# A graph attention kernel on one core: who issues the loads of the edge passes, and what releases them

## The chip, the cores and the metric

One core of a Trainium2 chip runs the whole program. The metric is the device time in microseconds; the median of three runs of the kernel before is 2209.21 us (2208.1 to 2209.51). Smaller is better.

## The reference, cut to what matters

Two graph transformer layers over 3,125 nodes and 50,000 edges sorted by destination, and after them a gated layer of experts. The change touches only the edge part of the two graph layers:

```python
q = x @ Wq + bq;  k = x @ Wk + bk;  v = x @ Wv + bv      # 4 heads of 64
e = edge_attr @ We                                       # 194 features an edge
kj, vj = k[src] + e, v[src] + e
logits = einsum('ehc,ehc->eh', q[dst], kj) / 8
m = segment_max(logits, dst);  ex = exp(logits - m[dst])
agg = segment_sum(vj * ex, dst) / segment_sum(ex, dst)
out = agg + x @ Ws + bs
```

## The kernel before, in words

**Tiles.** The edges are cut into 392 tiles of 128, the nodes into windows of 64. A slot is one tile seen against one window that it touches; there are 440 slots. Ten slots make a group, and a group is worked on as five pairs: pair p takes slot p (i = 0) and slot 5 + p (i = 1) together. `edge_pass` runs once for each of the two layers and has 44 groups, so 44 stages with work of a new group, and one more to finish. A stage u does the first half of the work of group u and the second half of group u - 1, pair by pair. Buffers have two parities, `par`, for even and odd groups. The loop `stages` writes the first three and the last two stages out and rolls the others, two to a turn.

**One pair.** SP loads the edge features `ft` (L216 to L220: it first reads the tile's number from `slots` into a register, L203, then issues one transfer; two of them to a pair). GpSimd gathers the k and v rows of the edges' sources out of `kv_table` into `work`, two indirect transfers of 128 rows of 2 KB to a pair (L872). TensorE multiplies features by `We` (L902, eight matmuls of 128x256) and picks queries by a one-hot matrix (L914, L917). VectorE adds e to both halves of the row (`join`, L1040), multiplies keys by queries (`product`, L1051) and reduces to logits (L1058). When a group's five pairs are done, the logits are turned (L937), scanned for segment maxima (L1068, L1072), turned back (L945, once a stage, from stage 1 on) and subtracted (L1081). In the next stage ScalarE takes the exponential (L1020), and weighs the value half of each row by it (`weigh`, L982, eight instructions to a pair); the result goes into the same row of `work`, over the keys. TensorE sums each window (L929) and ScalarE copies the sums to `res` (L992), which SP stores into `partials` (L833).

**What a row of `work` holds.** 264 numbers at the front for the weighed values and the exponentials, and from column KAT = 8 on the 512 gathered numbers, keys then values, so that the keys lie under the weighed values. A gather for group u, pair p, can start when TensorE has summed pair p of group u - 2 (`s_sum`, L869).

**Order on SP.** In stage u, SP waits for the last join of group u - 1 (L838), then issues for group u + 1: the copy of ten index columns (`index`, L214), two transfers with the node numbers of the edges in their windows, spread over 64 partitions each (`rows_of_nodes`, L209, into `drow`), and ten feature loads; then five stores of `res`, two of group u - 2 and three of group u - 1. GpSimd waits for the index copy before its first gather of a group (L865). VectorE turns `drow` into the one-hot matrix `hotT` at pair 2 of the stage before it is used (`turned_hot`, L1097), between its product of pair 2 and its join of pair 3, and builds the sums' matrix `seg` at pair 3 (L1090).

**Order on TensorE in step p of stage u.** Feature products two pairs ahead, queries one pair ahead, sums of pair p - 1 of group u - 1. A feature product waits for its own load and for the join two pairs before it, whose PSUM it overwrites.

Of the kernel before, what the change touches and what calls it, by code (L numbers as in the profile page):

```python
# [20 lines left out]
P = 128  # L21
N, D, H, C = 3125, 256, 4, 64
# [3 lines left out]
T = 392  # L26
EDGES = T * P
WIN = P // 2
# [3 lines left out]
G = 10  # L32
PAIRS = G // 2
# [3 lines left out]
HW = C + 1  # L37
ROW = H * HW + H
MAXAT = H * HW
KAT, VAT = 8, 8 + D  # L40
SLOT = VAT + D
NULL = S * WIN
CH, CR = 4, T // 4
# [14 lines left out]
BF16 = mybir.dt.bfloat16  # L58
I32 = mybir.dt.int32
U32 = mybir.dt.uint32  # L60
ds = bass.ds
# [18 lines left out]
def wait_alone(eng, sem, value, passed):  # L80


    eng.wait_ge(sem, value)
    eng.sem_inc(passed, 1)  # L84


def kernel_program(nc, a):
    with ExitStack() as ctx:
# [8 lines left out]
        k = {"ident": keep("ident", [P, P]), "tri": keep("tri", [P, P]), "ones": keep("ones", [P, P]),  # L97
             "rows": keep("rows", [P, NB], U32),
             "chain_rows": keep("chain_rows", [CR, 2, CH], I32), "chain_starts": keep("chain_starts", [CR, CH]),
             "chain_same": keep("chain_same", [P, T]), "chain_new": keep("chain_new", [H, 2, T]),  # L100
             "last": keep("last", [CR, CH, ROW])}
        s_last = [ctx.enter_context(nc.semaphore(f"lastRows{i}")) for i in range(2)]
        s_later = [ctx.enter_context(nc.semaphore(f"laterBlocks{i}")) for i in range(2)]
# [70 lines left out]
class EdgeLoads:  # L174
# [22 lines left out]
    def column(self, u, i, p):  # L197
        return u * G + i * PAIRS + p

    def tile_of(self, sp, u, i, p):  # L200
        col = self.column(u, i, p)
        col = slice(col, col + 1) if isinstance(u, int) else ds(col, 1)
        return sp.value_load(self.k["slots"][0:1, 0, col], min_val=0, max_val=T - 1)  # L203

    def rows_of_nodes(self, sp, u, par):
        for i in range(2):
            lo = self.column(u, i, 0)
            rows = self.tables["local"][lo:lo + PAIRS] if isinstance(u, int) else self.tables["local"][ds(lo, PAIRS)]
            sp.dma_start(self.drow[i * WIN:(i + 1) * WIN, par], rows[None].to_broadcast([WIN, PAIRS, P])  # L209
                         ).then_inc(self.s_dr[par], 16)  # L210

    def index(self, sp, u, par):
        col = slice(u * G, (u + 1) * G) if isinstance(u, int) else ds(u * G, G)
        sp.dma_start(self.si[:, par], self.k["src_col"][:, col]).then_inc(self.s_index[par], 16)  # L214

    def features(self, sp, u, par, p):  # L216
        for i in range(2):
            t = self.tile_of(sp, u, i, p)
# [537 lines left out]
def edge_pass(nc, a, tables, k, layer, loads, s_last):  # L756
# [5 lines left out]
    with ExitStack() as ctx:  # L762
        nm = f"e{layer}_"
        sb = lambda name, shape, dt=F32: ctx.enter_context(nc.sbuf_tensor(nm + name, shape, dt))
        sem = semaphores(nc, ctx, nm)
# [5 lines left out]
        s_w, s_index, s_dr, s_ft = loads.s_w, loads.s_index, loads.s_dr, loads.s_ft  # L771
        hotT = sb("hotT", [P, 2, PAIRS, P])
        q_odd = sb("q_odd", [P, PAIRS, D])
        work = sb("work", [P, 2, 2, PAIRS, SLOT])
        prod = sb("prod", [P, 2, 2, D])
        lg, mT = sb("lg", [P, 2, H, G]), sb("mT", [4 * G, 2, P])
        diff = sb("diff", [P, H, G])
# [3 lines left out]
            sem(n) for n in ("e", "q", "eInSbuf", "prod", "logits", "turned", "scan", "maxT", "diff",  # L781
                             "expw", "seg", "hotT", "weighted", "sums", "res", "maxBack", "maxcol"))
        s_tpassed, s_ppassed, s_apassed, s_odd = sem("tpassed"), sem("ppassed"), sem("apassed"), sem("oddQueries")
        s_g = [[sem(f"gathered{i}_{p}") for p in range(PAIRS)] for i in range(2)]
        s_st = [sem(f"stored{i}") for i in range(2)]
        block = ctx.enter_context(nc.Block())
# [12 lines left out]
        def is_last(u):  # L799
            return isinstance(u, int) and u == HALVES - 1  # L800

        def early(u, n):

            return isinstance(u, int) and u < n
# [8 lines left out]
            return u * G + i * PAIRS + p  # L813

        def all_slots(par):
            return work[:, par].rearrange("e i p x -> e (i p) x")

        def window_of(eng, u, i, p):
            col = column(u, i, p)
# [3 lines left out]
        def group(ap, u):  # L823
            return ap[:, u * G:(u + 1) * G] if isinstance(u, int) else ap[:, ds(u * G, G)]

        @block.sync
        def _(sp):
            def store(u, par, p):

                sp.wait_ge(s_res, u * PAIRS + (p + 1))  # L830
                lo = u * (G * WIN) + 2 * p * WIN
                rows = tables["part"][lo:lo + P] if isinstance(u, int) else tables["part"][ds(lo, P)]
                sp.dma_start(rows, res[:, par, p]).then_inc(s_st[par], 16)  # L833

            def stage(u, par, half2, has_a, has_c):
                if has_c:

                    sp.wait_ge(s_ee, u * PAIRS)  # L838
                if has_a and not is_last(u):
                    load_next(u, par)  # L840
                if has_c and not early(u, 2):
                    for p in range(PAIRS - 2, PAIRS):
                        store(u - 2, par, p)
                if has_c:
                    for p in range(PAIRS - 2):
                        store(u - 1, 1 - par, p)

            def load_next(u, par):
                loads.index(sp, u + 1, 1 - par)
                loads.rows_of_nodes(sp, u + 1, 1 - par)  # L850
                for p in range(PAIRS):
                    loads.features(sp, u + 1, 1 - par, p)

            stages(sp, stage)
            for p in range(PAIRS - 2, PAIRS):
                store(HALVES - 1, 1, p)
            for i in range(2):
                sp.wait_ge(s_st[i], 16 * PAIRS * (HALVES // 2))

        @block.gpsimd  # L860
        def _(pool):
            def stage(u, par, half2, has_a, has_c):
                if not has_a:
                    return
                wait_alone(pool, s_index[par], half2 * 16 + 16, s_ppassed)  # L865
                for p in range(PAIRS):
                    if not early(u, 2):

                        wait_alone(pool, s_sum, u * PAIRS + (p + 1 - 2 * PAIRS), s_ppassed)  # L869
                    for i in range(2):  # L870
                        g = i * PAIRS + p
                        nc.gpsimd.indirect_dma_start(work[:, par, i, p, KAT:SLOT], None, tables["kv"],  # L872
                                                     bass.IndirectOffsetOnAxis(si[:, par, g:g + 1], 0),
                                                     bounds_check=NP - 1, oob_is_err=False
                                                     ).then_inc(s_g[par][p], 16)

            def last_rows(c):

                until = min(HALVES - 1, (CR * (c + 1) - 1 + NW - 1) // G)
                for i in range(2):  # L880
                    wait_alone(pool, s_st[i], 16 * PAIRS * len(range(i, until + 1, 2)), s_ppassed)
                nc.gpsimd.indirect_dma_start(
                    k["last"][:, c], None, tables["part"][0:(until + 1) * G * WIN],
                    bass.IndirectOffsetOnAxis(k["chain_rows"][:, 0, c:c + 1].bitcast(U32), 0)).then_inc(s_last, 16)

            stages(pool, stage)
            for c in range(CH - 1):
                last_rows(c)

        @block.tensor  # L890
        def _(te):
# [41 lines left out]

# [42 lines left out]
        def _(act):  # L976
            def weigh(par, p):

                for i in range(2):
                    row = work[:, par, i, p]  # L980
                    for h in range(H):
                        mul = nc.scalar.activation(row[:, h * HW:h * HW + C], row[:, VAT + h * C:VAT + (h + 1) * C],  # L982
                                                   ACT.Copy, scale=row[:, h * HW + C:(h + 1) * HW])
                mul.then_inc(s_wv, 1)

# [48 lines left out]
        def _(v):  # L1034
# [58 lines left out]

            def turned_hot(u, par, use):

                v.wait_ge(s_dr[par], use * 32)
                nc.vector.tensor_scalar(hotT[:, par], drow[:, par], k["own_n"][:, 0:1], None, ALU.is_equal  # L1097
                                        ).then_inc(s_hotT, 1)

            def weigh(u, par, p):  # L1100

                for i in range(2):
                    row = work[:, par, i, p]
                    sums = row[:, 0:MAXAT].rearrange("e (h x) -> e h x", h=H)
                    mul = nc.vector.tensor_tensor(
                        sums[:, :, 0:C], row[:, VAT:SLOT].rearrange("e (h c) -> e h c", h=H),
                        sums[:, :, C:HW].to_broadcast([P, H, C]), ALU.mult)
                mul.then_inc(s_wv, 1)

# [805 lines left out]
```

## Time and profile before

| | us |
|---|---|
| median of three runs | 2209.21 |
| the profiled execution, its own time | 2207.72 |
| its span, first to last instruction | 2206.0 |
| TensorE, busy | 1932.2 (88%) |
| VectorE, busy | 1580.0 (72%) |
| ScalarE, busy | 1343.8 (61%) |
| GpSimd, busy | 1191.2 (54%) |
| mean granted TensorE clock | 0.947 of full speed |

The profiled execution lies 1.5 us under the median, and 1.7 us of it lie outside the span. The edge passes fill the time from about 138 to 888 us and from about 1042 to 1788 us of the span; before, between and after them stand the node blocks, the chain pass over the partial sums, and the experts. Engine times are shares of the whole span, and say little of one stage; DMA queues are not engines and have no busy time in this table. In a timeline a row merges neighbouring instructions of one kind, and the brackets hold the idle time of the engine before it and what ended it.

### The profile page before, as it was taken

The numbers are of one execution on the slowest core, as the hardware profiler recorded it, in microseconds if no ns is written. First come the engines' busy times: TensorE is split into PE (matmuls) and PEld (weight loads), VectorE is DVE, ScalarE is ACT, GpSimd is POOL, SyncE is SP. The second block draws the span as 40 slices with busy tenths as digits, with TensorE's granted clock in tenths as the row PEclk, the third lists the DMA queues.
The fourth block names the chain that finished last, engine by engine and source line by source line (L and its number), as shares of the span: only waits on it lengthen the run. The fifth ranks groups of instructions, "written<-read, shape, count | busy, mean of one in ns | idle before, by whom it ended". The sixth has DMA issues, their size and how long they took to land. (4 is left out here: it accounts for less than half of the span.)

```text
span 2206.0 us, 51506 instructions
## 1 busy us (share of the span) xinstructions
PE 1932.2 (88%) x9019; PEld 1179.8 (53%) x9020; DVE 1580.0 (72%) x2649; ACT 1343.8 (61%) x4751; POOL 1191.2 (54%) x1203
## 2 busy tenths in 40 slices
PE   5889999999999999498999999999999964399896
PEld 2346655555555555244565555555555544266654
DVE  7668888888888888565888888888888866522221
ACT  1228888887888887222588888888888853121111
POOL 3255655565656556243666556566555534255554
PEclk9999999999999999699999999999999975599998
DMA  5668888888888888665888888888888858523332
GB/s 174 172 195 251 256 255 250 249 251 246 257 249 255 250 246 252 204 193 174 259 246 252 249 254 254 253 253 257 252 251 257 246 180 279 175 44 54 52 53 32
DMA packets 344313, 470.45 MB, mean 213 GB/s; under 512 B 66427, under 2 KB 278883, under 8 KB 344262
## 3 DMA queue, kind: packets, MB, share of 16 engines
q0 software_dynamic: 85440, 230.94, 38.8%
q1 hardware_dynamic: 257982, 238.12, 34.5%
q10 hardware_dynamic: 840, 0.83, 0.1%
q8 instruction: 17, 0.28, 0.1%
q14 instruction: 34, 0.28, 0.0%
HBM read 393.44 MB, written 94.25 MB: 221 GB/s over the span
## 5 line engine op out<-in xcount | busy, mean ns | idle before, releaser
L872 POOL DMA_INDIRECT e_work<-kv_table,e_si x880 | 901.5, 1024 | 600.5 <-PE e_ps_s L929 310.5
L902 PE MATMUL e_ps_e<-e_we,e_ft 112*128 112x256 f32 x3520 | 883.7, 394 | 68.0 <-DMA e_ft<-in_ft 43.4
L982 ACT ACTIVATE e_work<-e_work 128x64 f32<-128x64 f32 x3440 | 868.1, 335 | 11.3
L902 PEld LDWEIGHTS e_ps_e<-e_we,e_ft 112*128 112x128 f32 x3520 | 638.0, 191 | 289.7 <-issue 155.2
L1040 DVE TENSOR_TENSOR e_work<-e_work,e_ps_e 128x1024 f32<-128x1024 f32 x440 | 534.0, 1214 | 47.5 <-DMA e_work<-kv_table,e_si 45.7
L1051 DVE TENSOR_TENSOR e_prod<-e_work,e_ps_q 128x512 f32<-128x512 f32 x440 | 297.9, 677 | 94.7 <-issue 93.5
L914 PE MATMUL e_ps_q<-q,e_hotT 64*128 x880 | 307.2, 429 | 15.7 <-issue 13.9
L1000 ACT COPY e_q_odd<-q 64x256 f32 x440 | 176.7, 402 | 223.8 <-issue 193.2
L917 PE MATMUL e_ps_q<-e_q_odd,e_hotT 64*128 64x256 f32 x880 | 307.5, 430 | 0.0
L1058 DVE TENSOR_REDUCE e_lg<-e_prod 128x8 f32<-128x512 f32 x440 | 299.3, 680 | 3.0
L929 PE MATMUL e_ps_s<-e_work,e_seg 128*64 128x264 f32 x1760 | 296.6, 418 | 1.7 <-issue 1.7
L914 PEld LDWEIGHTS e_ps_q<-q,e_hotT 64*128 64x128 f32 x880 | 130.0, 185 | 159.9 <-issue 159.9
L992 ACT COPY e_res<-e_ps_s 128x264 f32<-128x264 f32 x440 | 161.0, 366 | 69.6 <-PE e_ps_s L929 68.8
L929 PEld LDWEIGHTS e_ps_s<-e_work,e_seg 128*64 128x64 f32 x1760 | 89.0, 136 | 148.7 <-issue 144.0
L1844 ACT ACTIVATE x_hid<-x_ps_t 128x512 f32<-128x512 f32 x56 | 33.4, 597 | 209.5 <-PE x_ps_t L1803 209.5
L1756 POOL DMA_INDIRECT out<-x_y,x_rows x56 | 89.3, 1594 | 100.5 <-DMA out<-x_y,x_rows 71.9
L1867 DVE TENSOR_TENSOR x_pre<-x_ps_h,b 128x512 f32<-128x512 f32 x56 | 38.7, 692 | 143.8 <-PE x_ps_h L1793 143.8
L917 PEld LDWEIGHTS e_ps_q<-e_q_odd,e_hotT 64*128 64x128 f32 x880 | 130.0, 185 | 0.0
L1793 PE MATMUL x_ps_h<-w,x_zT 128*128 x224 | 111.2, 619 | 14.7 <-ACT x_zT L1838 12.2
L1097 DVE TENSOR_SCALAR e_hotT<-e_drow,own_n 128x640 f32<-128x640 bf16 x88 | 49.5, 562 | 98.3 <-DMA e_drow<-local_dst 90.7
L1813 PE MATMUL x_ps_y<-w,x_hid 128*128 x448 | 105.9, 379 | 0.8 <-ACT x_hid L1844 0.8
L1813 PEld LDWEIGHTS x_ps_y<-w,x_hid 128*128 128x128 f32 x448 | 85.1, 190 | 35.9 <-issue 27.3
(268 smaller groups left out, 1452.7 us busy)
## 6 DMA issues: line engine op xcount, KB each, us to landing
e_ft<-in_ft SPq DMA_DIRECT2D x880, 112.0 KB
partials<-e_res SPq DMA_DIRECT2D x440, 132.0 KB
e_drow<-local_dst SPq DMA_DIRECT2D x176, 80.0 KB
e_work<-kv_table,e_si POOLq DMA_INDIRECT x880
kv_table<-first_outs SPq DMA_DIRECT2D x25, 256.0 KB
kv_table<-middle_outs SPq DMA_DIRECT2D x25, 256.0 KB
w<-in_w1x SPq DMA_DIRECT2D x8, 512.0 KB, 7.8
w<-in_w2x SPq DMA_DIRECT2D x8, 512.0 KB, 8.0
```

Of the source, the lines that this page charges most:

```text
L872: nc.gpsimd.indirect_dma_start(work[:, par, i, p, KAT:SLOT], None, tables["kv"], bass.IndirectOffsetOnAxis(si[:, par, g:g + 1], 0), bounds ...
L902: mm = nc.tensor.matmul(ps_e[:, pair_slot(par, p), i], ft[:, par, i, p, c], we[:, c], start=(c == 0), stop=(c == 1))
L914: nc.tensor.matmul(ps_q[:, 0, 0:D], hotT[half_rows(0), par, p], k["q"][half_rows(0), ds(window, 1)].rearrange("p o d -> p (o d)"), start=T ...
L917: mm = nc.tensor.matmul(ps_q[:, 1, 0:D], hotT[half_rows(1), par, p], q_odd[half_rows(1), p], start=True, stop=True)
L929: mm = nc.tensor.matmul(ps_s[i * WIN:(i + 1) * WIN, pair_slot(par, p), 0:ROW], seg[:, par, i * PAIRS + p], work[:, par, i, p, 0:ROW], star ...
L982: mul = nc.scalar.activation(row[:, h * HW:h * HW + C], row[:, VAT + h * C:VAT + (h + 1) * C], ACT.Copy, scale=row[:, h * HW + C:(h + 1) * ...
L992: nc.scalar.copy(res[:, par, p], ps_s[:, pair_slot(par, p), 0:ROW]).then_inc(s_res, 1)
L1000: nc.scalar.copy(q_odd[half_rows(1), p], k["q"][half_rows(1), ds(window, 1)].rearrange("p o d -> p (o d)")).then_inc(s_odd, 1)
L1040: nc.vector.tensor_tensor(rows, rows, ps_e[:, pair_slot(par, p), :, None, :].to_broadcast([P, 2, 2, D]), ALU.add).then_inc(s_ee, 1)
L1051: nc.vector.tensor_tensor(prod[:, pair_slot(par, p)], work[:, par, :, p, KAT:VAT], ps_q[:, :, 0:D], ALU.mult).then_inc(s_prod, 1)
L1058: nc.vector.tensor_reduce(own, prod[:, pair_slot(par, p)].rearrange("p t (h c) -> p t h c", h=H), AX.X, ALU.add).then_inc(s_lg, 1)
L1813: mm = nc.tensor.matmul(ps_y[:, s, 0:D], hid[:, s, c * P:(c + 1) * P], k["w2"][:, ds(e, 1), c].rearrange("p o d -> p (o d)"), start=(c == ...
```

## The change

In `EdgeLoads`, the tile number is read without the check of its bounds, and `drow` is filled by one transfer where there were two: its source is seen as 2 by 64 (repeated) by 640 numbers, its destination is all 128 partitions. In `edge_pass`:

- weighed values, exponentials and maxima live in a tensor of their own, `wt`; `work` holds the gathered row alone, with the keys at column 0;
- a gather waits for the weighing of pair p of group u - 2 (`s_wv`), not for its sum;
- the ten index columns of the next group are copied by GpSimd itself, behind its ten gathers; only the first group's still come by a transfer;
- SP waits, before each pair's two feature loads of group u + 1, for TensorE's feature product of the same pair of group u; the node numbers are loaded behind the first pair's loads;
- a store is issued behind the feature loads of a later step: pairs 1 to 4 of group u - 2, then pair 0 of group u - 1.

Two tensors of flags, read by scans once in each `chain_pass`, become BF16.

```diff
-KAT, VAT = 8, 8 + D
+KAT, VAT = 0, D
...
-             "chain_same": keep("chain_same", [P, T]), "chain_new": keep("chain_new", [H, 2, T]),
+             "chain_same": keep("chain_same", [P, T], BF16), "chain_new": keep("chain_new", [H, 2, T], BF16),
...
-        return sp.value_load(self.k["slots"][0:1, 0, col], min_val=0, max_val=T - 1)
+        return self.nc.values_load_multi_w_load_instructions(
+            self.k["slots"][0:1, 0, col], engines=(mybir.EngineType.SP,), min_val=0, max_val=T - 1,
+            skip_runtime_bounds_check_because="slot_rows counts at most T begins, less one, and not below 0")[1][0]
...
     def rows_of_nodes(self, sp, u, par):
-        for i in range(2):
-            lo = self.column(u, i, 0)
-            rows = self.tables["local"][lo:lo + PAIRS] if isinstance(u, int) else self.tables["local"][ds(lo, PAIRS)]
-            sp.dma_start(self.drow[i * WIN:(i + 1) * WIN, par], rows[None].to_broadcast([WIN, PAIRS, P])
-                         ).then_inc(self.s_dr[par], 16)
+        rows = self.tables["local"][self.columns(u)].rearrange("(i q) e -> i (q e)", i=2)
+        sp.dma_start(self.drow[:, par].rearrange("p q e -> p (q e)"),
+                     rows[:, None].to_broadcast([2, WIN, PAIRS * P])).then_inc(self.s_dr[par], 16)
...
-        work = sb("work", [P, 2, 2, PAIRS, SLOT])
+        work, wt = sb("work", [P, 2, 2, PAIRS, SLOT]), sb("weighed", [P, 2, 2, PAIRS, ROW])
...
             def stage(u, par, half2, has_a, has_c):
-                if has_c:
-
-                    sp.wait_ge(s_ee, u * PAIRS)
-                if has_a and not is_last(u):
-                    load_next(u, par)
-                if has_c and not early(u, 2):
-                    for p in range(PAIRS - 2, PAIRS):
-                        store(u - 2, par, p)
-                if has_c:
-                    for p in range(PAIRS - 2):
-                        store(u - 1, 1 - par, p)
-
-            def load_next(u, par):
-                loads.index(sp, u + 1, 1 - par)
-                loads.rows_of_nodes(sp, u + 1, 1 - par)
+
+
                 for p in range(PAIRS):
-                    loads.features(sp, u + 1, 1 - par, p)
+                    if has_a and not is_last(u):
+                        wait_alone(sp, s_e, u * PAIRS + (p + 1), s_spassed)
+                        loads.features(sp, u + 1, 1 - par, p)
+                    if p + 1 < PAIRS:
+                        if not early(u, 2):
+                            store(u - 2, par, p + 1)
+                    elif has_c:
+                        store(u - 1, 1 - par, 0)
+                    if p == 0 and has_a and not is_last(u):
+                        if has_c:
+                            wait_alone(sp, s_hotT, u, s_spassed)
+                        loads.rows_of_nodes(sp, u + 1, 1 - par)
...
-                wait_alone(pool, s_index[par], half2 * 16 + 16, s_ppassed)
+                if isinstance(u, int) and u == 0:
+                    wait_alone(pool, s_index[0], 16, s_ppassed)
+                else:
+                    wait_alone(pool, s_taken, u, s_ppassed)
                 for p in range(PAIRS):
                     if not early(u, 2):
 
-                        wait_alone(pool, s_sum, u * PAIRS + (p + 1 - 2 * PAIRS), s_ppassed)
+                        wait_alone(pool, s_wv, u * PAIRS + (p + 1 - 2 * PAIRS), s_ppassed)
...
+                if not is_last(u):
+
+                    if has_c:
+                        wait_alone(pool, s_ee, u * PAIRS, s_ppassed)
+                    nc.gpsimd.tensor_copy(si[:, 1 - par], group(k["src_col"], u + 1)).then_inc(s_taken, 1)
...
-                                          seg[:, par, i * PAIRS + p], work[:, par, i, p, 0:ROW],
+                                          seg[:, par, i * PAIRS + p], wt[:, par, i, p],
...
-                    row = work[:, par, i, p]
+                    row, values = wt[:, par, i, p], work[:, par, i, p, VAT:SLOT]
...
-                v.wait_ge(s_dr[par], use * 32)
+                v.wait_ge(s_dr[par], use * 16)
```

## Rows read from the trace of the kernel before

**Rows 1.** The turned maxima, L945, once a stage, in five windows: durations, then first and last start.
```profile
L945 PE MATMUL e_ps_m<-ident,e_mT x43: 222/224/254, 162.0 to 879.5; 40*128 40x40 f32 x43
...
L945 PE MATMUL e_ps_m<-ident,e_mT x43: 222/224/253, 1065.3 to 1780.2; 40*128 40x40 f32 x43
...
L945 PE MATMUL e_ps_m<-ident,e_mT x6: 223/224/251, 162.0 to 243.1; 40*128 40x40 f32 x6
...
L945 PE MATMUL e_ps_m<-ident,e_mT x6: 223/224/252, 1065.3 to 1148.7; 40*128 40x40 f32 x6
...
L945 PE MATMUL e_ps_m<-ident,e_mT x3: 223/224/224, 210.8 to 243.1; 40*128 40x40 f32 x3
```

**Rows 2.** Timeline, 506 to 511 us: feature products on TensorE, e_hotT on VectorE, idle time in brackets.
```profile
506.71 1.99 PE L902 MATMUL e_ps_e<-e_we,e_ft 112*128 112x256 f32 x8
...
508.43 0.55 DVE L1097 TENSOR_SCALAR e_hotT<-e_drow,own_n 128x640 f32<-128x640 bf16 x1 [1.45 <-DMA e_drow<-local_dst]
...
510.88 1.99 PE L902 MATMUL e_ps_e<-e_we,e_ft 112*128 112x256 f32 x8 [0.94 <-DMA e_ft<-in_ft]
```

**Rows 3.** Waits of the whole span: waiter, releaser, us in total, times, longest.
```profile
POOL e_work L872 <- PE e_ps_s L929: 310.5, 280, 4.4
...
DVE e_hotT L1097 <- DMA e_drow<-local_dst: 90.7, 72, 2.5
...
DVE e_work L1040 <- DMA e_work<-kv_table,e_si: 45.7, 63, 6.3
...
PE e_ps_e L902 <- DMA e_ft<-in_ft: 43.4, 50, 1.8
```

**Rows 4.** Timeline of SP's queue over one stage: start, us from first to last of the merged.
```profile
502.84 0.56 SPq L214 DMA_DIRECT2D e_si<-src_col  x1
503.60 1.16 SPq L209 DMA_DIRECT2D e_drow<-local_dst  x2
505.62 10.85 SPq L219 DMA_DIRECT2D e_ft<-in_ft  x10
516.80 2.94 SPq L833 DMA_DIRECT2D partials<-e_res  x5
519.97 0.56 SPq L214 DMA_DIRECT2D e_si<-src_col  x1
```

**Rows 5.** The tile reads on SP, L203: durations in ns, smallest, median, largest.
```profile
L203 SPq FUSED_REGOPS  x1600: 37/152/181, 71.8 to 1778.6; - x178
...
L203 SPq SEQ_ASSERT  x880: 18/18/33, 72.0 to 1778.7; - x176
```

**Rows 6.** Timeline around one gather: weighing on ScalarE, gathers on GpSimd, e_seg on VectorE.
```profile
502.10 2.02 ACT L982 ACTIVATE e_work<-e_work 128x64 f32<-128x64 f32 x8
...
508.80 1.06 POOL L872 DMA_INDIRECT e_work<-kv_table,e_si  x1 [1.97 <-issue]
...
511.22 0.82 DVE L1090 TENSOR_TENSOR e_seg<-at_n,dst_col 128x640 f32<-128x640 f32 x1
...
511.47 1.45 POOL L872 DMA_INDIRECT e_work<-kv_table,e_si  x1 [0.30 <-issue]
```

**Rows 7.** Stretches: busy us of PE, PEld, DVE, ACT, POOL, then clock, DMA share, GB/s.
```profile
204.40:236.70 32.30, 32.25 (x165) 19.84 (x165) 28.47 (x43) 27.44 (x103) 20.09 (x21) 1.00 0.89 263
...
255.00:879.00 624.00, 589.53 (x2975) 360.17 (x2975) 518.44 (x763) 502.98 (x1849) 374.07 (x363) 1.00 0.85 251
...
1888.00:1893.00 5.00, 1.70 (x4) 1.16 (x4) 2.87 (x9) 0.00 (x0) 0.00 (x0) 0.50 1.02 362
```

**Rows 8.** GpSimd's copies of row numbers (L1743) and the scans over the 392 flags (L1307).
```profile
L1743 POOL COPY x_rows<-perm x26: 192/766/777, 1919.4 to 2168.5; 128x2 uint32 x16, 128x2 uint32<-128x2 uint32 x9, 128x6 uint32<-128x6 uint32 x1
...
L1307 DVE TENSOR_TENSOR_SCAN c_sofar<-chain_same,c_ps_in x6: 931/944/973, 916.5 to 1817.0; 128x392 f32<-128x392 f32 x4, 4x392 f32<-4x392 f32 x2
```

**Rows 9.** Timeline of SP in the setup: the four flag loads, and the load that waits for them.
```profile
54.53 2.13 SPq L298 DMA_DIRECT2D flags<-new_flags  x4
...
69.37 0.36 SPq L225 DMA_DIRECT2D e_we<-in_we  x1
```

More of the change, by code:

```diff
@@ L198, in column, with columns, tile_of @@
         return u * G + i * PAIRS + p
-    def tile_of(self, sp, u, i, p):
+    def columns(self, u):
+        return slice(u * G, (u + 1) * G) if isinstance(u, int) else ds(u * G, G)
+    def tile_of(self, u, i, p):
         col = self.column(u, i, p)
         col = slice(col, col + 1) if isinstance(u, int) else ds(col, 1)
-        return sp.value_load(self.k["slots"][0:1, 0, col], min_val=0, max_val=T - 1)
+        return self.nc.values_load_multi_w_load_instructions(
+            self.k["slots"][0:1, 0, col], engines=(mybir.EngineType.SP,), min_val=0, max_val=T - 1,
+            skip_runtime_bounds_check_because="slot_rows counts at most T begins, less one, and not below 0")[1][0]
     def rows_of_nodes(self, sp, u, par):
-        for i in range(2):
-            lo = self.column(u, i, 0)
-            rows = self.tables["local"][lo:lo + PAIRS] if isinstance(u, int) else self.tables["local"][ds(lo, PAIRS)]
-            sp.dma_start(self.drow[i * WIN:(i + 1) * WIN, par], rows[None].to_broadcast([WIN, PAIRS, P])
-                         ).then_inc(self.s_dr[par], 16)
+        rows = self.tables["local"][self.columns(u)].rearrange("(i q) e -> i (q e)", i=2)
+        sp.dma_start(self.drow[:, par].rearrange("p q e -> p (q e)"),
+                     rows[:, None].to_broadcast([2, WIN, PAIRS * P])).then_inc(self.s_dr[par], 16)
     def index(self, sp, u, par):
-        col = slice(u * G, (u + 1) * G) if isinstance(u, int) else ds(u * G, G)
-        sp.dma_start(self.si[:, par], self.k["src_col"][:, col]).then_inc(self.s_index[par], 16)
+        sp.dma_start(self.si[:, par], self.k["src_col"][:, self.columns(u)]).then_inc(self.s_index[par], 16)
     def features(self, sp, u, par, p):
         for i in range(2):
-            t = self.tile_of(sp, u, i, p)
+            t = self.tile_of(u, i, p)
             sp.dma_start(self.ft[:, par, i, p],
@@ L783, in edge_pass @@
         s_tpassed, s_ppassed, s_apassed, s_odd = sem("tpassed"), sem("ppassed"), sem("apassed"), sem("oddQueries")
+        s_spassed, s_taken = sem("spassed"), sem("taken")
         s_g = [[sem(f"gathered{i}_{p}") for p in range(PAIRS)] for i in range(2)]
@@ L815, in all_slots @@
         def all_slots(par):
-            return work[:, par].rearrange("e i p x -> e (i p) x")
+            return wt[:, par].rearrange("e i p x -> e (i p) x")
         def window_of(eng, u, i, p):
@@ L835, in stage @@
             def stage(u, par, half2, has_a, has_c):
-                if has_c:
-                    sp.wait_ge(s_ee, u * PAIRS)
-                if has_a and not is_last(u):
-                    load_next(u, par)
-                if has_c and not early(u, 2):
-                    for p in range(PAIRS - 2, PAIRS):
-                        store(u - 2, par, p)
-                if has_c:
-                    for p in range(PAIRS - 2):
-                        store(u - 1, 1 - par, p)
-            def load_next(u, par):
-                loads.index(sp, u + 1, 1 - par)
-                loads.rows_of_nodes(sp, u + 1, 1 - par)
-                for p in range(PAIRS):
-                    loads.features(sp, u + 1, 1 - par, p)
+                for p in range(PAIRS):
+                    if has_a and not is_last(u):
[10 more added lines that the diff above has]
+                        loads.rows_of_nodes(sp, u + 1, 1 - par)
             stages(sp, stage)
-            for p in range(PAIRS - 2, PAIRS):
+            for p in range(1, PAIRS):
                 store(HALVES - 1, 1, p)
@@ L979, in weigh @@
                 for i in range(2):
-                    row = work[:, par, i, p]
+                    row, values = wt[:, par, i, p], work[:, par, i, p, VAT:SLOT]
                     for h in range(H):
-                        mul = nc.scalar.activation(row[:, h * HW:h * HW + C], row[:, VAT + h * C:VAT + (h + 1) * C],
+                        mul = nc.scalar.activation(row[:, h * HW:h * HW + C], values[:, h * C:(h + 1) * C],
                                                    ACT.Copy, scale=row[:, h * HW + C:(h + 1) * HW])
@@ L1102, in weigh @@
                 for i in range(2):
-                    row = work[:, par, i, p]
-                    sums = row[:, 0:MAXAT].rearrange("e (h x) -> e h x", h=H)
+                    sums = wt[:, par, i, p, 0:MAXAT].rearrange("e (h x) -> e h x", h=H)
                     mul = nc.vector.tensor_tensor(
-                        sums[:, :, 0:C], row[:, VAT:SLOT].rearrange("e (h c) -> e h c", h=H),
+                        sums[:, :, 0:C], work[:, par, i, p, VAT:SLOT].rearrange("e (h c) -> e h c", h=H),
                         sums[:, :, C:HW].to_broadcast([P, H, C]), ALU.mult)
```

## The prediction

> **What bounds the kernel now.** I read the stages first, then the gaps inside one, then who is late, then the queue that everything late comes through. The turned maxima run once a stage, so they are a clock. From stage 1 to 43 they go from 162.0 to 879.5 us in layer 1 and from 1065.3 to 1780.2 us in layer 2 [rows 1]: 84 stages in 1432.4 us, 17.05 us each. The first five steps of each layer are shorter, 16.22 and 16.68 us, together 16.45, and the two from 210.8 to 243.1 us take 16.15 each [rows 1]. In that stretch TensorE is busy for 32.25 of 32.30 us [rows 7], so 16.15 us is what TensorE itself wants of a stage. The other 0.90 us times 84, 76 us in all, are waits, and they are missing early in a layer and there later.
>
> Inside a late stage the reader is to see the feature products start at 506.71 and 510.88 us, 4.17 us apart, with 0.94 us of idle time put down to the load of `ft`; and `hotT` idle for 1.45 us for `drow` [rows 2], which pushes back the join behind it, and so the feature product that needs that join. Over the span VectorE waits 90.7 us for `drow` (72 times), TensorE 43.4 us for `ft` (50 times), VectorE 45.7 us for gathers (63 times) [rows 3]. These overlap each other and the slack of VectorE, so they aren't added up; the 76 us are the most that they can cost.
>
> All of them are things that SP issues or that wait for such. SP's queue [rows 4] goes from one index copy at 502.84 to the next at 519.97 us, 17.13 us, in back-to-back rows: index 0.76 us (502.84 to 503.60), two row loads and the way to the first feature load 2.02 us (to 505.62; the transfers are 0.68 apart), ten feature loads at (10.85 - 0.32) / 9 = 1.17 us each, five stores and the loop 3.17 us (516.80 to 519.97). It waits for nothing. So SP's instruction stream, not a transfer, sets the 17.05 us: it is ahead at the start of a layer and falls behind until everything lands just too late.
>
> **The change part by part.**
>
> Reads unchecked: each of the ten tile reads loses an assertion (0.018 us) and the check's register operations (median 0.152) [rows 5], 0.17 us in all, and two gaps between instructions. A gap I take as 0.04 us, an estimate: the seven instructions of a load last some 0.3 us less than the 1.17 from load to load. So 0.25 us a load, 2.5 a stage; with no gap counted it would be 1.7, and SP's stage below 0.8 longer, which changes nothing.
>
> Index copies leave SP: 0.76 us. One row load where there were two: 0.68. Added are five waits on TensorE and one on `hotT`, at some 0.15 us (a register operation and a semaphore instruction with their gaps, an estimate on the same gaps): 0.9. SP's stage: 17.13 - 2.5 - 0.76 - 0.68 + 0.9 = 14.1 us, 2.0 under TensorE's 16.15. SP is no longer the bound. What queues behind its waits: a feature load waits for the same pair's product one stage earlier, so it is issued some four pairs, over 12 us, ahead of its use (in rows 2 and 4 the loads began at 505.62 us and the first was used at 510.88). The row load, behind the first of them, moves ahead by more than a pair too. The stores lie behind these waits, but their sums are ready a pair earlier, and a slot of `res` is wanted again only a stage later; I cost them at nothing. A store's wait could hold a feature load behind it only if ScalarE were more than four pairs late.
>
> Gathers: pair 0 of a group was weighed at 502.10 + 2.02 = 504.12 us; its next gather started at 508.80 [rows 6], after the sum and after the index copy issued at 502.84 [rows 4]. Released by the weighing it can start 4 us earlier, and the 45.7 us of waits for gathers should nearly go.
>
> GpSimd gets the copy. Its nearest row is a copy of two columns, 0.77 us [rows 8]; below, the 0.19 of the same row; above, 0.77 and as much again until the first gather restarts. Ten gathers are 10 x (1.00 + 0.30) = 13.0 us [rows 6], so GpSimd's stage is 13.2 to 14.6 us, under 16.15. I cost the copy at nothing; that cover is gone above 3.1 us. VectorE's stage is 518.44 us over 624 / 17.2 = 36.3 stages, 14.3 us [rows 7], which leaves 1.85.
>
> A gather whose issue ran beside `seg` (0.82 us) took 1.45 us and not 1.0 [rows 6]; so those two engines hinder each other here by about 0.4 us. The Trainium skill (SBUF, State Buffer, "Who interferes with whom") says that a VectorE instruction with two SBUF inputs and a GpSimd instruction that reads SBUF exclude each other; by that rule the new copy could hold `seg` for its whole length, 0.77 us, still inside VectorE's 1.85.
>
> Weighed values apart: the same eight instructions, one sum matmul of the same 264 columns. Nothing. BF16 flags: eight scans outside the loop, about 0.94 us each [rows 8]; between nothing and half of it, 3.8 us less; I take nothing, as no row shows a scan over 16-bit numbers; both ends are inside the range.
>
> Sum: TensorE's 16.15 us would save 84 x 0.90 = 76. I don't take all of it. SP was ahead in the early steps too, and these averaged 16.45 with a few late gathers and one step in which TensorE's clock fell. I take 16.40, nearer to that mean than to the best pair of stages, as gathers only get earlier. 84 x 0.65 = 55 us. From the profiled execution's own 2207.72 that is 2153; the median of the runs is 1.5 above it, so 2155.
>
> **The rivals.**
>
> Full relief: all stages at 16.15, 2209 - 76 = 2133.
>
> Reads not shorter: if the check stays, SP needs 14.1 + 2.5 = 16.6 us and keeps the pace; 84 x 0.45 = 38, 2171. Against it: the assertion is a row of its own, and its going is what the edit asks for.
>
> The node-row load turns narrow. Before, both sides of each load begin with a dimension of 64; now the source begins with one of 2. Suppose the transfer then runs on two of the 16 DMA engines. It moves 2 x 80 KB a stage. In the good stretch the engines moved 263 GB/s at a share of 0.89 [rows 7]: 18.5 GB/s for a busy engine, 0.89 x 16.15 = 14.4 us a stage. Two engines would each get 82 KB where they had 10: 3.9 us more, 18.3 us in all. But busy isn't saturated: at 362 GB/s and a share of 1.02 [rows 7] it is 22.2 GB/s for each, so the stage's 265 KB for each engine are 12.0 us, and 3.2 more make 15.2. So the two engines' load lies between 15.2 and 18.3 us, around TensorE's 16.15; every other transfer has a part on these engines and lands with them. For it: four flag loads (220 KB each, outermost dimension 10) issued at 54.53 us held the next load until 69.37 [rows 9]: 0.88 MB in under 15 us, some 60 GB/s, though that stage has other limits too. Against it: the loads of a stage are now spread evenly and 12 us ahead. At the middle, 16.8 us, it saves 84 x 0.25 = 21, 2188.
>
> The Trainium skill (DMA: Bandwidth & Descriptors, "Why a DMA increments its semaphore by 16 and not by 1") has this as a rule: a transfer uses the largest number of engines up to 16 that divides the slowest dimension of both sides, which here is 2, and the lowest-numbered ones.
>
> Slower: the same mechanism past its turning point. Once two engines need more than 17.05 us a stage, they are a worse bound than SP was. Halfway from there to 18.3, at 17.7, it costs 84 x 0.65 = 55: 2264.
>
> **How the numbers follow.** The forecast, 2155, gets 0.50; full relief 0.13; reads not shorter 0.04; narrow load, partly paid, 0.20; narrow load past 17.05 us 0.09; the rest, 0.04, is a stage that ends within 0.05 us of before. A measurement of this kernel can tell about 0.2%, 4.4 us, from no change. Faster 0.87, same 0.04, slower 0.09. The range runs from 2130, full relief and a little of the scans, to 2210, which takes in the narrow load as long as it doesn't cost more than SP did; what is left out is mostly the slower case.
>
> **What would show it.** Right: L945 at 16.2 to 16.6 us a stage through the whole layer; SP's queue with gaps in which it waits for TensorE; waits for `drow`, `ft` and gathers nearly gone from the list; feature loads about 0.92 us apart. Full relief shows TensorE idle nowhere. Wrong by the check: loads still 1.17 us apart. Wrong by the narrow load: waits for `ft`, `drow` or gathers remain or grow though all were issued over 10 us ahead, SP waits, and DMA shares look no higher than before. GpSimd as the bound would show its gathers back to back at 1.3 us with VectorE waiting for them.

## The result, and the profile after

The changed kernel takes 2184.03 us (median of four runs, 2172.14 to 2193.19), the kernel before 2209.36 (four runs, 2208.1 to 2211.9): a ratio of 0.9881, with an interval of 0.9861 to 0.9902. The forecast was 2155; the gain is 25 us where 54 were forecast. The profiled execution of the changed kernel has a span of 2178.9 us, 27.1 less than before.

The turned maxima (now L955) answer to [rows 1]; these windows end one stage before the end of each layer, as there:

```profile
L955 PE MATMUL e_ps_m<-ident,e_mT x43: 222/223/253, 168.6 to 860.8; 40*128 40x40 f32 x43
...
L955 PE MATMUL e_ps_m<-ident,e_mT x43: 222/224/253, 1052.0 to 1751.1; 40*128 40x40 f32 x43
```

Together 692.2 + 699.1 = 1391.3 us for 84 stages, 16.56 us each where it was 17.05: 41.1 us gained. But the first maxima of a layer come later than before. The feature products, one row a layer, show where each layer begins:

```profile
L912 PE MATMUL e_ps_e<-e_we,e_ft x1760: 379/379/785, 140.6 to 868.9; 112*128 112x256 f32 x196
...
L912 PE MATMUL e_ps_e<-e_we,e_ft x1760: 379/379/797, 1023.5 to 1759.2; 112*128 112x256 f32 x196
```

From the first product to the first maxima it is 168.6 - 140.6 = 28.0 and 1052.0 - 1023.5 = 28.5 us. Before, it was 23.6 in layer 1 (first product at 138.4, first maxima at 162.0) and 23.2 in layer 2 (1042.1, 1065.3). So 9.7 us of the 41.1 are given back in the first stage of the layers, and 4 more elsewhere.

The waits, with the columns of [rows 3]:

```profile
POOL e_work L877 <- ACT e_weighed L992: 274.4, 223, 5.0
...
DVE e_hotT L1107 <- DMA e_drow<-local_dst: 53.3, 40, 3.9
...
DVE e_work L1050 <- DMA e_work<-kv_table,e_si: 21.5, 8, 5.3
```

GpSimd's long wait is now for the weighing, the waits for features are gone, those for gathers are half (8 waits, the long ones in the first stages). What is left in the layers is `hotT` waiting for the node rows `drow`: fewer times than before (40 for 72), about as long on average (1.3 us), and at worst longer (3.9 us for 2.5). SP's own waits show that it isn't behind any more:

```profile
SPq L84 <- PE e_ps_e L912: 214.5, 318, 6.5
SPq L837 <- ACT e_res L1002: 51.0, 26, 6.1
```

One stage in layer 2, SP's queue; it answers to [rows 4]:

```profile
1242.96 1.22 SPq L222 DMA_DIRECT2D e_ft<-in_ft  x2
1244.49 0.37 SPq L837 DMA_DIRECT2D partials<-e_res  x1
1245.12 0.62 SPq L213 DMA_DIRECT2D e_drow<-local_dst  x1
1246.70 1.22 SPq L222 DMA_DIRECT2D e_ft<-in_ft  x2
1248.17 0.38 SPq L837 DMA_DIRECT2D partials<-e_res  x1
```

and VectorE's `hotT` of this stage and of the one before it, answering to [rows 2]:

```profile
1238.18 0.55 DVE L1107 TENSOR_SCALAR e_hotT<-e_drow,own_n 128x640 f32<-128x640 bf16 x1 [0.73 <-DMA e_drow<-local_dst]
...
1256.59 0.73 DVE L1107 TENSOR_SCALAR e_hotT<-e_drow,own_n 128x640 f32<-128x640 bf16 x1 [2.78 <-DMA e_drow<-local_dst]
```

The reader is to see that the load issued at 1245.12 us lets `hotT` start at 1256.59, 11.5 us later, and VectorE stood idle for it. The one before was issued at 1229.14 and waited for until 1238.18, 9.0 us. Before, the first of the two loads was issued at 503.60 and `hotT` started, after a wait as well, at 508.43 [rows 2, 4]: 4.8 us. Over both layers, the loads that `hotT` waited for landed 8.6 to 12.2 us after their issue in the changed kernel, and 3.3 to 6.0 us after it in the kernel before. The time from issue to need, the lead, is 1256.59 - 2.78 - 1245.12 = 8.7 us and 8.3 us in the two stages shown, where it was 508.43 - 1.45 - 503.60 = 3.4. So the loads are issued earlier than they were and land later still.

The long stretch, answering to the second row of [rows 7]:

```profile
255.00:840.00 585.00, 575.57 (x2921) 353.07 (x2920) 507.60 (x747) 491.60 (x1816) 370.55 (x391) 1.00 0.92 263
```

TensorE is busy for 98.4% of it, where it was 94.5%.

### The profile page after: what moved, and what is told of

The parts are those of the page before. It is cut to its first block and busy times, and to the rows that moved or that the text cites. A ratio compares the mean times of both kernels' runs of the same rounds, so it can differ in the third digit from the quotient of the medians.

```text
span 2178.9 us, 50332 instructions
## 1 busy us (share of the span) xinstructions
PE 1934.3 (89%) x9019; PEld 1183.7 (54%) x9020; DVE 1580.1 (73%) x2649; ACT 1339.4 (61%) x4751; POOL 1201.4 (55%) x1289
## 5 line engine op out<-in xcount | busy, mean ns | idle before, releaser
L992 ACT ACTIVATE e_weighed<-e_work,e_weighed 128x64 f32<-128x64 f32 x3440 | 868.1, 335 | 11.3
L939 PE MATMUL e_ps_s<-e_weighed,e_seg 128*64 128x264 f32 x1760 | 296.3, 418 | 1.4 <-issue 1.4
L939 PEld LDWEIGHTS e_ps_s<-e_weighed,e_seg 128*64 128x64 f32 x1760 | 89.0, 136 | 148.1 <-issue 146.6
L1802 PE MATMUL x_ps_h<-w,x_zT 128*128 x224 | 111.0, 618 | 16.3 <-ACT x_zT L1847 11.5
L731 PE MATMUL first_out<-first_w,first_zT 128*128 128x512 f32 x200 | 96.9, 630 | 0.0
```

What stands on the lines that cost most here:

```text
L992: mul = nc.scalar.activation(row[:, h * HW:h * HW + C], values[:, h * C:(h + 1) * C], ACT.Copy, scale=row[:, h * HW + C:(h + 1) * HW])
```

## The experiments

Here a transfer of node rows is called narrow where its outermost dimension is 2 and wide where it is 64; the split form is the changed kernel with two wide ones.

Theory at the outset: freeing SP gave the gain (unchecked reads above all), and the single node-row transfer, whose slowest dimension is 2, took half of it back. Rivals: the row load is harmless and something else of the change costs the time; or the gain isn't SP's. All ratios are to the kernel before on the same chip.

**The row load as two transfers again,** in the changed kernel:

```diff
-        rows = self.tables["local"][self.columns(u)].rearrange("(i q) e -> i (q e)", i=2)
-        sp.dma_start(self.drow[:, par]..., rows[:, None].to_broadcast([2, WIN, PAIRS * P]))
+        for i in range(2):
+            ...
+            sp.dma_start(self.drow[i * WIN:(i + 1) * WIN, par], rows[None].to_broadcast([WIN, PAIRS, P]))
...
-                v.wait_ge(s_dr[par], use * 16)
+                v.wait_ge(s_dr[par], use * 32)
```

> The changed kernel with the node rows loaded by two transfers of 64 partitions again, in the same place; nothing else differs. Theory N (the single transfer runs on two DMA engines, and its late landing is what is left of the waits): the waits of e_hotT for e_drow, 53.3 us in 40, go to under 5 us, the stages fall from 16.54 to 16.15-16.25 us, and stage 0 of each layer loses its 4 to 5 us too; 84 x 0.35 + 9 = about 40 us, so 2135 to 2150 us, ratio to before 0.967 to 0.973. Theory L (the row load lands late because of its place behind SP's pacing, or because all transfers land late at this pace): the waits stay, and SP's 0.7 us more for the second transfer change nothing; 2175 to 2195 us. TensorE's own 16.15 us a stage can't be passed under either.

Measured: 2133.23 us (2128.97 to 2134.72), ratio 0.9648 (0.9633 to 0.9664). That is 2 us under the expected band, and full relief: the merging costs 51 us, and the rest of the change gives 77. No wait of `hotT` is left in the list of waits, and the same stretch reads, with TensorE busy for 99.8% of it:

```profile
255.00:840.00 585.00, 583.85 (x2973) 359.25 (x2969) 518.90 (x762) 498.42 (x1849) 372.73 (x399) 1.00 0.91 268
```

Its maxima come every 16.14 us ((840.1 - 162.3) / 42), in layer 2 as well ((1699.9 - 1022.1) / 42):

```profile
L957 PE MATMUL e_ps_m<-ident,e_mT x43: 222/224/252, 162.3 to 840.1; 40*128 40x40 f32 x43
```

**Is it the number of transfers, or their shape?** The changed kernel with two transfers, both with 2 as the outermost dimension (pairs 0 to 2 and pairs 3 to 4):

```diff
+        for lo, hi in ((0, 3), (3, PAIRS)):
+            sp.dma_start(self.drow[:, par, lo:hi]..., rows[:, lo:hi]...[:, None].to_broadcast([2, WIN, (hi - lo) * P]))
```

> The changed kernel with two transfers for the node rows, but each with 2 as the outermost dimension of its source (three and two of the five slot rows of each half, to all 128 partitions). Theory N: the number of transfers doesn't matter, the outermost dimension does; e_hotT waits as in the changed kernel, 40 to 100 us in total, and the time is 2180 to 2210 us. Rival (what matters is that two transfers are in flight where there was one): as the split form, 2135 to 2150 us.

Measured: 2219.66 us (2197.19 to 2227.57, ten runs), ratio 1.0040 (1.0013 to 1.0067), 10 us above the expected band. As many transfers as the split form, the same bytes, and 86 us more: the number of transfers isn't what matters. The two also differ in their pieces, 256 of 512 or 768 bytes a stage here where the split form has 128 of 1280 (11264 more packets over 88 loads, by the lines below); but the changed kernel has those same 128 and is slow too, so it is the shape. Two narrow ones are worse than one by 35 us, perhaps for the smaller pieces; `hotT` waits 81.6 us in 57 waits (`DVE e_hotT L1109`).

The profile's line of DMA packets points to two engines. The kernel before:

```profile
DMA packets 344313, 470.45 MB, mean 213 GB/s; under 512 B 66427, under 2 KB 278883, under 8 KB 344262
```

the kernel before with the narrow load (the next experiment):

```profile
DMA packets 341673, 470.44 MB, mean 209 GB/s; under 512 B 63787, under 2 KB 276243, under 8 KB 341622
```

the changed kernel:

```profile
DMA packets 329287, 469.97 MB, mean 216 GB/s; under 512 B 51403, under 2 KB 263859, under 8 KB 329238
```

and the changed kernel with the split load:

```profile
DMA packets 331927, 469.98 MB, mean 221 GB/s; under 512 B 54043, under 2 KB 266499, under 8 KB 331878
```

Both pairs differ by 2640 packets under 512 B, with the bytes unchanged. The 88 row loads of a run account for it if each engine of a transfer adds one small packet: two transfers on 16 engines have 32, one on two engines has 2, and 88 x 30 = 2640. With one transfer on 16 engines it would be 88 x 16 = 1408. The kernel with two narrow transfers has the same number of transfers as the split form, and its line is

```profile
DMA packets 340728, 469.97 MB, mean 213 GB/s; under 512 B 51580, under 2 KB 275300, under 8 KB 340679
```

It has 2463 packets under 512 B less than the split form, where 88 x (32 - 4) = 2464 would be expected, and 177 more than the changed kernel, where 88 x 2 = 176 would be. Two engines for an outermost dimension of 2, and 16 for one of 64, is the rule of the Trainium skill (DMA: Bandwidth & Descriptors, "Why a DMA increments its semaphore by 16 and not by 1") which the prediction cited; the trace agrees, by 2640. Which two engines they are, no row shows.

**The narrow load alone, in the kernel before:**

```diff
-        for i in range(2):
-            ...
+        rows = table.rearrange("(i q) e -> i (q e)", i=2)
+        sp.dma_start(..., rows[:, None].to_broadcast([2, WIN, PAIRS * P])).then_inc(self.s_dr[par], 16)
```

> The kernel before with only its node-row load made one transfer, as the change has it. Theory N: in the changed kernel this load took 9 to 12 us from issue to use; here it is issued only some 5 us ahead of e_hotT, so e_hotT waits 4 to 6 us in every stage; less what VectorE has to spare this is 3 to 5 us a stage, 250 to 430 us: 2450 to 2640 us. Theory L: SP saves 0.7 us a stage and is the bound, so the kernel gets faster, 2150 to 2175 us.

Measured: 2261.66 us (2256.82 to 2270.42), ratio 1.0244 (1.0221 to 1.0267). Harmful, as the theory said, but by 51 us between the medians (54 by the ratio), an eighth to a fifth of the size expected. The wait did not stay with `drow`, as the waits of this kernel show:

```profile
DVE e_work L1040 <- DMA e_work<-kv_table,e_si: 169.8, 131, 9.2
...
DVE e_hotT L1097 <- DMA e_drow<-local_dst: 27.9, 23, 3.0
```

`hotT` waits less than before [rows 3], although the load lands late here too, as this load and its `hotT` show:

```profile
527.00 0.66 SPq L209 DMA_DIRECT2D e_drow<-local_dst  x1
...
536.39 0.59 DVE L1097 TENSOR_SCALAR e_hotT<-e_drow,own_n 128x640 f32<-128x640 bf16 x1 [1.41 <-DMA e_drow<-local_dst]
```

It was waited for until 9.4 us after its issue, but its lead was 8.0 us and not the 5 of the expectation: SP has one transfer less to issue, the stages are longer (17.4 to 17.5 us), and SP ran further ahead of VectorE. Waits for gathers went from 45.7 to 169.8 us. That the gathers' shares on the two loaded engines came late is the likely reading; no row shows single engines.

**The changed kernel once more,** unedited:

> The changed kernel unchanged, beside the others on the same chip, since its four times spread over 21 us. All theories: 2172 to 2195 us. If the spread comes from the narrow row load, the split form's times lie within 3 us of each other, and these don't.

Measured: 2184.16 us (2178.7 to 2190.45), ratio 0.9889 (0.9862 to 0.9915); `hotT` waits 51.4 us, 37 times. The result stands. The four runs lie 12 us apart here and 21 at first; the split form's lie 6 apart, not within the 3 that were expected, so the spread alone decides nothing.

**Too many bytes for two engines, or too late for this use?** The narrow load kept, but issued at the head of SP's stage, ahead of the first wait on TensorE and the first features:

```diff
+                if has_a and not is_last(u):
+                    if has_c:
+                        wait_alone(sp, s_hotT, u, s_spassed)
+                    loads.rows_of_nodes(sp, u + 1, 1 - par)
                 for p in range(PAIRS):
...
-                    if p == 0 and has_a and not is_last(u):
-                        ...
```

> The changed kernel, the node rows still in one narrow transfer, but issued at the head of SP's stage, ahead of the wait for the first pair and its loads: some 3 us earlier. Theory N1 (the narrow transfer costs by its own latency: 9 to 12 us from issue to use on two engines, against a lead of 8.5): with a lead near 12 us most of the waits of e_hotT (53 us) go; 2135 to 2155 us. Theory N2 (it costs because two engines are full for the whole stage, so that any lead is used up): waits stay above 40 us, 2170 to 2190 us.

Measured: 2138.61 us (2137.89 to 2140.73), ratio 0.9680 (0.9664 to 0.9696): 45 of the 51 us are back, and the four runs lie 3 us apart, with a narrow load all the same. SP's row loads in the timeline:

```profile
499.85 0.62 SPq L213 DMA_DIRECT2D e_drow<-local_dst  x1
...
516.33 0.62 SPq L213 DMA_DIRECT2D e_drow<-local_dst  x1
```

and `hotT` on VectorE over the same time:

```profile
511.21 0.55 DVE L1107 TENSOR_SCALAR e_hotT<-e_drow,own_n 128x640 f32<-128x640 bf16 x1
...
527.42 0.55 DVE L1107 TENSOR_SCALAR e_hotT<-e_drow,own_n 128x640 f32<-128x640 bf16 x1
```

The load has 11.1 to 11.4 us here and `hotT` doesn't wait; over the whole span it waits for `drow` 3 times, 1.2 us in all. The stages run at the pace of the split form, 16.11 us a step (43 steps). The maxima of layer 1 here, and then in the split form:

```profile
L955 PE MATMUL e_ps_m<-ident,e_mT x44: 222/224/295, 166.1 to 858.7; 40*128 40x40 f32 x44
...
L957 PE MATMUL e_ps_m<-ident,e_mT x44: 222/224/296, 162.3 to 855.2; 40*128 40x40 f32 x44
```

So the narrow load can be carried at TensorE's pace; in the changed kernel it only had too little lead. What is left against the split form lies in the first stages: 26.8 us from first product to first maxima in layer 1 (139.3 to 166.1) against 23.1 (139.2 to 162.3).

**The checks on the reads, alone and the other way round.** First the changed kernel with split rows and checked reads:

```diff
-        return self.nc.values_load_multi_w_load_instructions(..., skip_runtime_bounds_check_because=...)[1][0]
+        return self.nc.sync.value_load(self.k["slots"][0:1, 0, col], min_val=0, max_val=T - 1)
```

> The split form (two wide row transfers) with the checked reads of the tile numbers put back. Theory S (SP's instruction stream sets the pace as soon as it is longer than TensorE's 16.15 us): the split form's SP stage is 14.7 us by its trace, the checks add 10 x 0.25 = 2.5, so 17.0 to 17.3 us a stage and 2200 to 2225 us, which is nothing gained against the kernel before. Rival (the new order with its long leads is what gained the time, and the checks matter little): 2135 to 2160 us.

Measured: 2248.88 us (2246.1 to 2254.9), ratio 1.0183 (1.0161 to 1.0205), 24 us over the expected band, and slower than before, though its loads are wide. SP's own waits for TensorE:

```profile
SPq L84 <- PE e_ps_e L912: 19.8, 19, 4.0
```

VectorE's for the node rows:

```profile
DVE e_hotT L1107 <- DMA e_drow<-local_dst: 134.7, 72, 3.9
```

and one of these loads in SP's timeline:

```profile
513.97 1.19 SPq L213 DMA_DIRECT2D e_drow<-local_dst  x2
```

with the `hotT` that waits for it:

```profile
517.56 0.74 DVE L1107 TENSOR_SCALAR e_hotT<-e_drow,own_n 128x640 f32<-128x640 bf16 x1 [1.48 <-DMA e_drow<-local_dst]
```

SP hardly waits, so it is the bound again, and slower than before: the stages take 17.43 to 17.47 us by the maxima, a little over the expected 17.0 to 17.3. In the new order the node rows come behind the first features of the stage: 3.6 us from issue to use, which is the wide load's landing time here, and `hotT` waits for them. With the checks in, the rest of the change loses 38 us.

Then the kernel before with nothing but the checks removed, the same edit in reverse:

> The kernel before with only the checks of its tile reads removed. Theory S: SP's stage falls from 17.13 to 14.6 us, under TensorE's, and most of the 76 us go: 2135 to 2165 us, the upper end if the node rows and gathers, still issued late in the stage, keep some waits. Rival (the order and the releases gained it): 2190 to 2209 us.

Measured: 2155.92 us (2152.88 to 2156.68), ratio 0.9755 (0.9739 to 0.9771). One line gives 54 us, and no wait for `drow` is in its list. Its ten feature loads last 8.41 us in SP's queue (from 507.93), where they lasted 10.85 [rows 4]. What stays are waits for gathers, since they are still released by the sum; the row of its waits:

```profile
DVE e_work L1042 <- DMA e_work<-kv_table,e_si: 74.7, 134, 6.4
```

**Gathers released by the sum again,** in the split form: `s_wv` becomes `s_sum` in GpSimd's wait.

> The split form with the gathers released by TensorE's sum of the pair again, not by ScalarE's weighing. Gathers then start about 3 us later, at a lead of 5.5 to 6.5 us where a gather takes 6.1 us from issue to landing by the changed kernel's profile. If the earlier release matters, VectorE waits for gathers 30 to 60 us in total and the time is 2140 to 2160 us; if not, 2128 to 2138 us as the split form.

Measured: 2155.8 us (2155.46 to 2158.95), ratio 0.9763 (0.9747 to 0.9779): 23 us more than the split form, with this row among its waits:

```profile
DVE e_work L1052 <- DMA e_work<-kv_table,e_si: 113.7, 160, 5.2
```

against 16.1 us, 10 waits, in the split form. The time is that of the kernel before without checks: as long as gathers wait for the sum, pacing, index copy and flags together bring nothing that shows.

**Indices by SP's transfer again,** in the split form, behind the node rows:

```diff
+                        if has_c:
+                            wait_alone(sp, s_ee, u * PAIRS, s_spassed)
+                        loads.index(sp, u + 1, 1 - par)
...
-                    nc.gpsimd.tensor_copy(si[:, 1 - par], group(k["src_col"], u + 1)).then_inc(s_taken, 1)
```

> The split form with the ten index columns copied by a transfer on SP again, behind the node rows; GpSimd does no copy. SP's stage becomes 14.7 + 0.76 and a wait, 15.6 us, still under 16.15, and the index is issued over 8 us ahead of its first gather. Theory S: no change, 2128 to 2140 us. Rival (GpSimd's own copy was part of the gain, as the first gather of a group waited for the index in the kernel before): 2140 to 2160 us, with GpSimd waiting for e_si.

Measured: 2132.05 us (2129.8 to 2135.74), ratio 0.9662 (0.9646 to 0.9678): the same as the split form's within the intervals. Leaving the copy to GpSimd is worth nothing once SP has slack. It also costs nothing; in the trace of the kernel with `s_sum`:

```profile
515.91 0.20 POOL L887 COPY e_si<-src_col 128x10 uint32 x1
```

**Split and early together:**

> The split form (two wide row transfers) with the node rows issued at the head of SP's stage. Its stages stand at TensorE's 16.15 us already and e_hotT doesn't wait, so an earlier issue has nothing to give: 2128 to 2138 us, as the split form. If something of the row load's place still cost time, it would be under 2125 us.

Measured: 2129.8 us (2127.91 to 2131.94), ratio 0.9653 (0.9636 to 0.9669), not to be told from the split form. TensorE is the bound in both, and more lead has nothing to hide.

Not tried: one single transfer in a wide shape, the paced order of SP by itself, the BF16 flags by themselves, and the column order of keys and values by itself.

## Why the prediction was right or wrong

**The bound: right.** SP's instruction stream set the 17.05 us. Removing the checks alone gave 54 us; putting them back cost 116 in the split form.

**SP's stage: right.** Two feature loads last 1.22 us in the changed kernel's queue, less 0.32 for the second's own: 0.90 apart, where 0.92 was forecast, and the ten of the kernel before without checks give the same, (8.41 - 0.32) / 9. SP waits for TensorE, as forecast. With the checks and two row loads, the prediction's sum would be 14.1 + 2.5 + 0.68 = 17.3 us; the stages then took 17.45. TensorE's own 16.15 us was right as well: 16.14 in the split form.

**Gathers: right in kind, and worth more than I gave them.** They are the whole difference between 2156 and 2133. The copy on GpSimd costs 0.20 us, at the lower end of 0.19 to 0.77, and nothing on the path. It never ran beside `seg` in the changed kernel (their starts are 4.9 us apart at the nearest), so no run shows whether one would hold the other. The prediction's reading of the one gather of 1.45 us doesn't hold in general: most of the gathers that ran beside `seg` there took 1.0 us, and `seg` 0.81 to 0.89.

**The step that failed is the one row load "where there were two: 0.68".** In the sum it stood as a gain of 0.68 us for SP, and "moves ahead by more than a pair" as enough lead. Its landing time was not in the forecast at all. The wide loads landed 4.8 us after issue [rows 2, 4], 6.0 at most; the narrow one was waited for until 8.6 to 12.2 us after it, more than the lead of about 8.5 that it got. The merging costs 51 us, where the sum had a gain for SP, and that gain was worth nothing, as SP had slack. The case stood among the rivals, at 0.20, with 2188 us, 4 from the median.

**But that rival was not right in its mechanism.** It priced the load as work, 15.2 to 18.3 us a stage for two engines, around TensorE's pace. The same load issued earlier gives 2139, so those engines do keep up; what decided was latency against lead. Its other half, that transfers beside the narrow one land late with it, has the gathers of the kernel before with the narrow load for it (169.8 us of waits for 45.7). Of its signs, waits for `drow` remained and SP waited; but the DMA share was to look no higher than before, and it went from 0.85 to 0.92. That its number came close is partly luck: it is the middle of a wide bracket. The slower rival (2264) fell in this kernel for the same reason.

**A second miss offset part of the first.** I took 16.40 us a stage, reading the first steps' mean of 16.45 as a residue of late gathers and clock that would stay. Without the narrow load it is 16.14, so full relief (0.13) was what the rest of the change gives: the forecast was 22 us too cautious there and 51 too hopeful on the load, 29 in sum.

**Where the 51 us lie:** 84 x (16.56 - 16.14) = 35 in the stages, 28.0 - 23.1 = 5 in the first stage of layer 1 and 28.5 - 22.9 = 6 in that of layer 2 (the split form's first product starts at 999.2, its first maxima at 1022.1), the remaining 5 not followed. In that first stage of the changed kernel, joins wait for gathers:

```profile
149.94 1.22 DVE L1050 TENSOR_TENSOR e_work<-e_work,e_ps_e 128x1024 f32<-128x1024 f32 x1 [1.79 <-DMA e_work<-kv_table,e_si]
...
155.67 1.22 DVE L1050 TENSOR_TENSOR e_work<-e_work,e_ps_e 128x1024 f32<-128x1024 f32 x1 [3.32 <-DMA e_work<-kv_table,e_si]
```

and in the split form less:

```profile
148.34 1.22 DVE L1052 TENSOR_TENSOR e_work<-e_work,e_ps_e 128x1024 f32<-128x1024 f32 x1 [1.26 <-DMA e_work<-kv_table,e_si]
...
151.28 1.22 DVE L1052 TENSOR_TENSOR e_work<-e_work,e_ps_e 128x1024 f32<-128x1024 f32 x1 [0.53 <-DMA e_work<-kv_table,e_si]
```

The gathers themselves are issued at the same pace, one every 1.31 us, in both. Those of the third pair were issued from 146.55 us on and landed 9.1 us later in the changed kernel, behind the narrow load issued at 146.20, and 6.1 us later (from 145.16 on) in the split form. That they share engines with the narrow row load is argued from this, not shown. The waits for gathers alone differ by only some 2 us up to 200 us (10.1 and 7.9), so they aren't the whole of the 5.

## What to carry to other kernels

Merging transfers to save a queue its instructions can cost more than it saves: look at the outermost dimension of both sides, and compare the time from issue to first use of the merged load with its lead, not only the engines' load. When an issuing engine is the bound, look first at what its instructions do that isn't issuing (here a check on each read was worth 54 of 77 us). And after such a relief, undo the parts one by one: some (here the index copy) are worth nothing once the old bound is gone, and one (the merged load) hid two thirds of the gain, 51 of 77 us.

## What the runs showed of the hardware

- A transfer of 160 KB with 2 as outermost dimension was waited for until 8.6 to 12.2 us after its issue (changed kernel); two wide ones of 80 KB, until 3.3 to 6.0 (kernel before). Those that nobody waited for may have landed sooner.
- It adds 2 small packets where the two wide ones add 32 (2640 over 88 loads), and two narrow ones add 4 (2463 fewer than two wide ones): a count in the profile that tells how many engines a transfer uses, if each adds one.
- A high DMA share says little of whether transfers are late: 0.92 in the changed kernel with TensorE 98.4% busy, 0.91 in the split form at 268 GB/s with 99.8%.
- The check on a register read costs SP 0.27 us a read (feature loads 1.17 us apart with it, 0.90 without), more than the 0.17 us of its own instructions.
- GpSimd's copy of 128x10 numbers took 0.20 us, where copies of 128x2 elsewhere had a median of 0.77 [rows 8], so size alone doesn't set that time.
